# A decoder layer on eight cores: linear attention by token halves of four heads, with the first half's norm, queries and cross-attention steps placed among the second half's work

## Chip, cores and metric

One Trainium2 chip, all 8 cores. Every core computes one batch element of its own and exchanges nothing with the others. The metric is the device time of the slowest core in microseconds, as the median of several executions.

## What is computed

Per core `x` and `ctx` are 512 tokens of 256 channels, in f32. Three residual blocks, each followed by a layer norm:

```python
q, k, v = x @ w_qkv            # 16 heads of 64
gate = sigmoid(x @ w_gate)
q, k = elu(q) + 1, elu(k) + 1  # causal linear attention
out = sum_s<=t (q_t.k_s) v_s / (sum_s<=t q_t.k_s + 1e-6) * gate
x = layernorm(x + out @ w_out)
# cross-attention, 16 heads of 16, softmax over 512 context tokens
x = layernorm(x + softmax((x@W_q+b_q)(ctx@W_k+b_k)^T / 4) (ctx@W_v+b_v) @ W_o + b_o)
# spectral layer: FFT over channels, complex 256x256 weight, inverse FFT, bias
x = layernorm(x + real(ifft(fft(x) @ w)) + bias)
```

## The kernel before

Everything is written by hand: a stream of instructions for each engine, semaphores between them, and eight PSUM banks (T0, T1, PJ0, PJ1, S0, S1, OA, OB), each of which is "claimed" by TensorE only when its last reader has counted it as evacuated. The order of the work on an engine is the order of the code, and every engine works through its own list strictly in turn.

f32 precision on a fast matmul comes from splitting. Every operand of a projection is kept as a high part rounded to the matmul's f32 format (ScalarE, the copy of `split` at L669) and a low part, the difference (VectorE, L824). `three` (L319) issues three matmuls for each product: high by high, high by low, low by high.

The linear attention runs over eight **pairs** of heads, each over all 512 tokens in four blocks of 128 (`for p in range(PAIRS)` on every engine). A pair on TensorE is: scores of the four blocks in two row halves of the array (L392), keys by token (L398, three transposes), the next pair's query projection, the contributions to the running key-value states (L405), the next pair's key projection, the turn of the pair before (L413), two value-and-gate projections in most pairs (`values_gate`), and four `attend` calls (L426), the last three with a carried state. Every second pair adds the output projection of two pairs. VectorE masks (L847), sums states (L838, L840), finishes the elu (L829), makes the low part of the turned block (L815) and divides and gates (L854 to L861).

After the last pair come the first norm of all 512 tokens, the turn of the normed tokens, the query projection and the matrix of the spectral layer, which is folded into one 256x256 matrix (`spectrum` L459, `mix_matrix` L510).

The cross-attention keeps keys and queries as stacks: every operand as three bf16 parts, six products of parts (`TERMS`), 16 rows each, so 96 rows of the array for a head, plus two rows that carry the negated row maximum of each query. SyncE puts these stacks together with small transfers (L223, twelve for the keys, twelve for the queries). There are two kinds of work on them:

- 64 **row units** (`scores_by_query`, L537): one matmul of 512 columns gives 128 queries of one head against all keys, and VectorE takes its maximum (L960). Each group of four heads and 256 tokens needs eight of them before its maxima can go into the stack.
- 32 **key steps** (`STEPS`): four matmuls of 256 columns (L561) for 128 keys, four heads and 256 queries, two exponentials on ScalarE (L781), and `weigh` (L572), which multiplies by the values in four column tiles of the array.

Twenty row units run ahead of the first key step (`AHEAD`), and two more in every key step until they are used up in step 21. The attention output of the first 256 tokens is turned, projected and normed in steps 22 to 28. Behind the last step stands a tail: the second half's projection, norm, spectral layer, norms and the stores.

## Time and profile before

| | |
|---|---|
| median of 3 runs | 228.09 us (227.85 to 228.4) |
| profiled execution, its own time | 228.72 us |
| its span on the slowest core (core 2) | 226.9 us |
| spans of all cores | 219.6 to 226.9 us |
| TensorE matmul busy | 201.2 us, 89% |
| TensorE weight load busy | 142.2 us, 63% |
| VectorE busy | 146.8 us, 65% |
| ScalarE busy | 110.6 us, 49% |
| GpSimd busy | 27.3 us, 12% |
| transfers | 13.51 MB, 60 GB/s over the span |

The span is from the first to the last instruction of the slowest core; the time has 1.8 us more around it. Busy time of TensorE includes matmuls that wait in its pipeline, so the share alone does not say that the array was at its peak, and below full clock the same matmuls take longer and count as more busy time.

### The profile page before, as it was taken

Reading aid. Unit: us, or ns where it says so; the run is one execution under the profiler, and the core shown is the slowest. Engines: PE = TensorE matmul, PEld = TensorE weight load, DVE = VectorE, ACT = ScalarE, POOL = GpSimd, SP = SyncE. Lnnn points to the kernel's source line nnn. Section 1 sums busy time; section 2 is a strip of 40 time slices with the busy share of each in tenths; the row PEclk is TensorE's granted clock in tenths of the full one; section 3 lists DMA queues with packets and bytes.
Section 4 is the critical chain, followed back from the end, with each engine's and each line's share of the span. In section 5 each row is a group of like instructions: output and inputs, shape, how many; then the busy total and the mean of one; then the engine's idle time right before and its main releaser. Section 6 shows DMA issues by size and latency. Waiting matters only on the chain.

```text
span 226.9 us, 3764 instructions; the slowest of 8 cores (219.6 to 226.9 us)
## 1 busy us (share of the span) xinstructions
PE 201.2 (89%) x1436; PEld 142.2 (63%) x1436; DVE 146.8 (65%) x349; ACT 110.6 (49%) x220; POOL 27.3 (12%) x28
## 2 busy tenths in 40 slices
PE   0765899999999999999999985989999999999960
...
DVE  1322385887876776585865464799789898362284
...
PEclk9996999999999999999999999555999999999997
...
GB/s 136 255 158 340 198 139 48 1 3 1 11 84 0 79 119 155 19 17 217 3 1 0 0 3 81 58 12 71 60 1 0 4 5 4 1 0 3 0 0 92
DMA packets 8769, 13.51 MB, mean 60 GB/s; under 512 B 1200, under 2 KB 6000, under 8 KB 8752
## 3 DMA queue, kind: packets, MB, share of 16 engines
...
q0 software_dynamic: 128, 0.26, 1.3%
...
q14 instruction: 6, 0.05, 0.1%
q10 hardware_dynamic: 144, 0.00, 0.0%
...
## 4 chain that ended last, share of the span: by engine, by line
PE 70%; DVE 13%; DMA 7%; ACT 4%; SPq 2%; issue 2%; ACTq 0%; DVEq 0%
PE ps_PJ L319 18%; PE ps_OA L572 8%; DMA arena<-in_w_vg 6%; PE ps_T L561 5%; PE ps_S L537 4%; PE ps_S L392 4%; DVE rowmax L960 4%; PE ps_T L319 3%; PE ps_OB L426 3%; PE ps_OA L426 3%; PE ps_PJ L459 2%; PE ps_PJ L561 2%; PE ps_S L319 2%; DVE state L840 2%; PE ps_PJ L537 2%
## 5 line engine op out<-in xcount | busy, mean ns | idle before, releaser
L960 DVE TENSOR_REDUCE rowmax<-ps_S 128x1 f32<-128x512 f32 x43 | 28.2, 684 | 6.5 <-PE ps_S L537 5.9
L781 ACT ACTIVATE arena<-ps_T 128x512 f32<-128x512 f32 x43 | 24.8, 595 | 9.9 <-PE ps_T L561 9.8
L537 PE MATMUL ps_S<-keys_area,arena 96*128 96x512 bf16 x43 | 19.7, 467 | 3.4 <-DMA arena<-arena 2.6
L572 PE MATMUL ps_OA<-arena,v 128*32 128x256 f32 x256 | 20.9, 398 | 0.2 <-ACT arena L774 0.2
L561 PE MATMUL ps_T<-arena,keys_area 98*128 98x256 bf16 x86 | 16.8, 284 | 0.0
L672 ACT ACTIVATE arena<-ps_PJ 128x512 f32<-128x512 f32 x16 | 9.6, 597 | 13.3 <-PE ps_PJ L319 13.1
L960 DVE TENSOR_REDUCE rowmax<-ps_PJ 128x1 f32<-128x512 f32 x21 | 14.4, 684 | 1.4 <-PE ps_PJ L537 0.8
L319 PE MATMUL ps_PJ<-ta_hi,wqk_hi 128*128 128x512 f32 x32 | 14.1, 439 | 0.6 <-DVE wqk_lo L824 0.6
L781 ACT ACTIVATE arena<-ps_PJ 128x512 f32<-128x512 f32 x21 | 12.5, 596 | 3.6 <-PE ps_PJ L561 3.5
L829 DVE SCALAR_TENSOR_TENSOR arena<-arena 128x512 f32<-128x512 f32 x16 | 11.0, 690 | 3.8 <-ACT arena L673 3.6
L561 PEld LDWEIGHTS ps_T<-arena,keys_area 98*128 98x128 bf16 x86 | 7.7, 102 | 8.0 <-issue 6.2
L319 PE MATMUL ps_PJ<-ta_hi,wqk_lo 128*128 128x512 f32 x32 | 12.6, 394 | 0.0
L290 POOL MEMSET keys_area<- 2x8192 bf16 x1 | 6.9, 6920 | 46.9 <-DVE wqk_lo L824 46.9
L319 PE MATMUL ps_PJ<-ta_lo,wqk_hi 128*128 128x512 f32 x32 | 12.6, 392 | 0.0
L847 DVE TENSOR_TENSOR arena<-ps_S,ident_mask 128x512 f32<-128x512 f32 x16 | 10.3, 684 | 2.7 <-PE ps_S L392 2.7
L682 ACT ACTIVATE arena<-ps_T 128x384 f32<-128x384 f32 x8 | 3.9, 490 | 15.7 <-PE ps_T L398 15.7
L572 PEld LDWEIGHTS ps_OA<-arena,v 128*32 128x32 f32 x256 | 5.1, 109 | 9.5 <-issue 8.3
L537 PEld LDWEIGHTS ps_S<-keys_area,arena 96*128 96x128 bf16 x43 | 4.3, 103 | 10.0 <-DVE rowmax L960 5.9
L677 ACT ACTIVATE v<-ps_PJ 128x256 f32<-128x256 f32 x10 | 3.8, 384 | 13.5 <-PE ps_PJ L319 13.5
L319 PE MATMUL ps_PJ<-wvg_hi,ta_hi 128*128 128x512 f32 x20 | 8.7, 434 | 1.7 <-DVE arena L829 1.7
L319 PE MATMUL ps_S<-tb_hi,wx_hi 128*128 128x512 f32 (+1 forms) x8 | 3.8, 475 | 7.1 <-DVE wx_lo L824 7.1
L537 PE MATMUL ps_PJ<-keys_area,arena 96*128 96x512 bf16 x21 | 9.9, 472 | 0.0
...
## 6 DMA issues: line engine op xcount, KB each, us to landing
keys_area<-arena SPq DMA_DIRECT2D x12, 128.0 KB, 5.8
...
keys_area<-in_w_vg SPq DMA_DIRECT2D x2, 512.0 KB, 15.0
keys_area<-in_w_qk SPq DMA_DIRECT2D x2, 512.0 KB, 15.8
arena<-in_w_out SPq DMA_DIRECT2D x2, 512.0 KB, 3.9
...
```

Of the source, the lines that this page charges most:

```text
L290: pool.memset(ks[STACK:STACK + 2], 1.0).then_inc(filled, 1)
L319: last = pe.matmul(out, lhs[i], rhs[j], start=start and n == 0, stop=stop and n == 2, skip_group_check=True)
L392: last = pe.matmul(ps[SB[h]][:, ch], k1[hd, p % 2, ch], q1[hd, p % 2, ch], start=True, stop=True)
L426: last = pe.matmul(o[:, h * V1:(h + 1) * V1], sT[:, h, ch], v1[:, (p // 2) % 2, c, 2 * (p % 2) + h, :], start=(c == 0 and h == 0), stop=Tr ...
L537: pe.matmul(ps[bank][:], qs[0:STACK, h, t * P:(t + 1) * P], ks[0:STACK, h, :], start=True, stop=True).then_inc(full_dve[bank], 1)
L561: last = pe.matmul(ps[bank][:, e * HALF:(e + 1) * HALF], ks[0:STACK + 2, h, kt * P:(kt + 1) * P], qs[0:STACK + 2, h, u * HALF:(u + 1) * HA ...
L572: last = pe.matmul(ps[OA][32 * j:32 * j + 32, 0:HALF], v2[:, kt, 4 * (grp % 4) + j, :], probs[:, n % 2, j, :], start=(kt == 0), stop=(kt = ...
L672: act.activation(e_part[:, side, :], ps[PJ[side]][:], ACT.Exp)
L781: act.activation(probs[:, n % 2, 2 * jj:2 * jj + 2, :], ps[bank][:].rearrange("p (h t) -> p h t", h=2), ACT.Exp).then_inc(evacuated[bank], 1)
L829: dve.scalar_tensor_tensor(dst, e_part[:, side, :], 1.0, r_part[:, side, :], ALU.min, ALU.add).then_inc(evacuated[PJ[side]], 1)
L847: dve.tensor_tensor(sT[:, h, :].rearrange("p (c t) -> p c t", c=NT), ps[SB[h]][:].rearrange("p (c t) -> p c t", c=NT), causal.unsqueeze(1) ...
L960: dve.tensor_reduce(dst, ps[bank][:], X, ALU.max).then_inc(evacuated[bank], 1)
```

## The change

**Linear attention.** A unit is now four heads (a quad) of one token half (256 tokens, two blocks) instead of two heads of all tokens. Eight units: four of the first half, then four of the second. `within` and `carried` keep the states. Each unit makes its own two value-and-gate projections, its output projection follows one unit later into bank T1, and `add_projected` adds the residual on VectorE. The second half's `x_turned` replaces the first's in `ta_hi`, `ta_lo` (piece XTB).

**What stands among the second half.** The first half's norm in unit 4 (`NORM_IN`, on VectorE without a root), its queries in unit 5, four row units in unit 6 and two in unit 7, which has no next unit to project for. The second half's last output projection, norm and queries, and the spectral matrix, are placed into key steps 0 to 12.

**Cross-attention.** Two f32 parts instead of three bf16 parts, so three products, 48 rows (50 with the maxima). Two heads lie at partitions 0 and 64 (`SIDES`), and a row unit is now two matmuls, one in each half of the array's rows, into two banks, with two maxima: 32 row units of two heads. Rows 0 to 15 use S0 and S1 alone; from 16 on they rotate over S0, S1 and T1. A key step is four matmuls in two halves of rows, alternating.

**Loads.** The order begins with what unit 0 needs. Seven of the low parts (`LOWS_POOL`) go from VectorE to GpSimd. The keys' stacks are 24 transfers instead of 12, and the queries' 12 instead of 24.

The diff, cut to its core:

```diff
-TERMS = [(0, 0), (1, 0), (2, 0), (0, 1), (1, 1), (0, 2)]
...
+TERMS = [(0, 0), (1, 0), (0, 1)]
```
```diff
+        HIGHS = (XTA, QK0A, QK0B, VG0, CTX, KEY, VALUE, QK1, VG1, OUT0, QK2, VG2, OUT1, QK3, VG3, XTB, OUT2, QO, OUT3)
+        LOWS_DVE = (XTA, QK0A, QK0B, VG0, CTX, KEY, VALUE, QK1, QK2, QK3, XTB, QO)
+        LOWS_POOL = (VG1, OUT0, VG2, OUT1, VG3, OUT2, OUT3)
+        HIGHS_AFTER_UNIT = {0: (QK2, VG2), 1: (OUT1, QK3, VG3), 2: (XTB, OUT2), 3: (QO, OUT3)}
+        LOWS_AFTER_UNIT = {0: QK2, 1: QK3, 2: XTB, 3: QO}
+        QK, VG, OUT = (QK0B, QK1, QK2, QK3), (VG0, VG1, VG2, VG3), (OUT0, OUT1, OUT2, OUT3)
...
         STEPS = [(grp, kt) for grp in range(NG) for kt in range(NT)]
-        UNITS = NG * 8
-        AHEAD = 20
-        MAXIMA_AFTER = {8 * grp + 10: grp for grp in range(NG)}
+        ROW_UNITS = NG * 4
+        ROWS_AT = {0: 6, 1: 7, 4: 10, 5: 11, 6: 12, 7: 13, **{n: n + 8 for n in range(8, 24)}}
+        ROWS_BESIDE_SPECTRUM = ((8, 9), (14, 15))
+        MAXIMA_AT = {2: 1, 6: 2, 8: 3, 12: 4, 16: 5, 20: 6, 24: 7}
         TURN_STEPS = {4 * grp + 5: grp for grp in range(NG - 1)}
```
```diff
+            load(QK3, CTX)
+            load(VG3, KEY, VALUE)
+            def term_rows(n, m):
+                return slice(m * ROWS + n * HD, m * ROWS + (n + 1) * HD)
+            sp.wait_ge(filled, 6)
+            for bank in TB:
+                sp.wait_ge(evacuated[bank], VALUES_USE[bank])
+            for m in range(SIDES):
+                sp.wait_ge(key_low, m + 1)
+                for dst, first, end in zip(ks_parts, KEYS_FROM, KEYS_FROM[1:]):
+                    heads = slice(first * HD, end * HD)
+                    for n, (part, _query_part) in enumerate(TERMS):
+                        src = (keys_high[heads, m], keys_low[m][heads])[part]
+                        sp.dma_start(dst[term_rows(n, m)].bitcast(F32), src.bitcast(F32)).then_inc(keys_stacked[m], 16)
+                    ones_at = dst[m * ROWS + STACK:m * ROWS + STACK + 2].rearrange("p j (n t) -> p (j n) t", t=P)
+                    sp.dma_start(ones_at.bitcast(F32), ones_pair[:].unsqueeze(1).to_broadcast([2, (end - first) * NT, P])
+                                 ).then_inc(keys_stacked[m], 16)
```
```diff
+            for n in LOWS_POOL:
+                wait_high(pool, n)
+                pool.tensor_tensor(pieces[n][1], pieces[n][2], pieces[n][0].bitcast(F32), ALU.subtract
+                                   ).then_inc(low_by_pool, 1)
```
```diff
+            def scores_by_query(k):
+                u, j, t = row_unit(k)
+                if k % (2 * PER_SIDE) == 0:
+                    for m in range(SIDES):
+                        if u == 0:
+                            pe.wait_ge(keys_stacked[m], KEYS_IN_PLACE)
+                        pe.wait_ge(queries_stacked[u][m], QUERIES_IN_PLACE)
+                banks = row_banks(k)
+                for bank in banks:
+                    claim(bank)
+                row_use[k] = [(bank, uses[bank]) for bank in banks]
+                for m, bank in enumerate(banks):
+                    r = rows_of(m, STACK)
+                    pe.matmul(ps[bank][:], qs[u][r, j, (t % 2) * P:(t % 2 + 1) * P], ks_of(j, r, slice(0, T)),
+                              start=True, stop=True).then_inc(full_dve[bank], 1)
```
```diff
+            for i in range(1, UNITS):
+                scores(i)
+                keys_by_token(i)
+                if i < LAST:
+                    project_side(i + 1, 0)
+                turn_gated(i - 1)
+                if i == QUERIES_IN:
+                    turn_x1(0, T0)
+                if i == FIRST_MAXIMA_IN:
+                    scores_by_query(0)
+                if i == LAST:
+                    max_rows(0, T0)
+                contributions(i)
+                if i < LAST:
+                    project_side(i + 1, 1)
+                if i == FIRST_MAXIMA_IN:
+                    scores_by_query(1)
+                if i == LAST:
+                    scores_by_query(4)
+                    attend(i, 0)
+                out_project(i - 1)
+                if i == QUERIES_IN:
+                    project_queries(0, T0)
+                if i < LAST:
+                    values_gate(i + 1, 0, PJ0)
+                    attend(i, 0)
+                if i == FIRST_MAXIMA_IN:
+                    scores_by_query(2)
+                if i < LAST:
+                    values_gate(i + 1, 1, PJ1)
+                else:
+                    scores_by_query(5)
+                attend(i, 1)
+                if i == FIRST_MAXIMA_IN:
+                    scores_by_query(3)
```
```diff
             for n, (grp, kt) in enumerate(STEPS):
                 if kt == 0:
-                    pe.wait_ge(mrow_landed[grp % 2], 32 * (grp // 2 + 1))
-                for jj in range(2):
-                    scores_by_key(n, jj)
-                    query_unit(AHEAD + 2 * n + jj)
-                    if jj == 1 and n > 0:
-                        weigh(n - 1)
+                    pe.wait_ge(mrow_landed[grp % 2], 64 * (grp // 2 + 1))
+                scores_by_key(n)
+                if n in ROWS_AT:
+                    scores_by_query(ROWS_AT[n])
+                if n > 0:
+                    weigh(n - 1)
                 if n in TURN_STEPS:
                     turn_back(TURN_STEPS[n])
-                if n in (TURN_ATT, TURN_FIRST):
+                if n in MAXIMA_AT:
+                    max_rows(MAXIMA_AT[n], OB)
+                if n == TURN_GATED:
+                    turn_gated(LAST)
+                if n == PROJECT_GATED:
+                    out_project(LAST)
+                if n == TURN_X1:
+                    turn_x1(1, T1)
+                if n == PROJECT_QUERIES:
+                    project_queries(1, T1)
+                if n in SPECTRUM_AT:
+                    spectrum(SPECTRUM_AT[n])
+                if n == MIX_AT:
+                    mix_matrix()
+                if n == TURN_ATT:
```
```diff
+            for i in range(1, UNITS):
+                mask()
+                if i < LAST:
+                    elu(i + 1, 0)
+                low_pair(T1, OG_HALF)
+                if i == QUERIES_IN:
+                    low_pair(T0, X1_HALF)
+                if i == FIRST_MAXIMA_IN:
+                    row_maxima(0)
+                if i == LAST:
+                    max_rows(0, T0)
+                sum_states(i)
+                if i < LAST:
+                    elu(i + 1, 1)
+                if i == FIRST_MAXIMA_IN:
+                    row_maxima(1)
+                if i == LAST:
+                    row_maxima(4)
+                    gated(i, 0)
+                add_projected(i - 1)
+                if i == QUERIES_IN:
+                    low_queries(0, T0)
+                if i == NORM_IN:
+                    first_norm(0)
+                if i < LAST:
+                    gated(i, 0)
+                if i == FIRST_MAXIMA_IN:
+                    row_maxima(2)
+                if i == LAST:
+                    row_maxima(5)
+                gated(i, 1).then_inc(og_ready, 1)
+                if i == FIRST_MAXIMA_IN:
+                    row_maxima(3)
+                if i in LOWS_AFTER_UNIT:
+                    split(LOWS_AFTER_UNIT[i])
             for n, (grp, kt) in enumerate(STEPS):
-                for jj in range(2):
-                    query_unit(AHEAD + 2 * n + jj)
+                if n in ROWS_AT:
+                    row_maxima(ROWS_AT[n])
```

(`first_norm` is two BN_STATS on SBUF, the variance, three Newton steps and the scaling. `max_rows` turns the eight maxima of a group of four row units. Those of group 0 are turned in unit 7.)

TensorE before, from the end of the last pair to the first row units (`arena` and `keys_area` hold the stacks). The spectral matrix, the turned x1, 24 query matmuls (left out here) and the rest of the matrix all stand ahead of the first row unit:

```order
L459 MATMUL ps_PJ1<-arena 128x256 x4
L510 MATMUL ps_OA<-arena,land 128x256 x4
L325 MATMUL ps_T0<-ident_mask,xw 128x128 x2
L325 MATMUL ps_T1<-ident_mask,xw 128x128 x2
L325 MATMUL ps_OB<-ident_mask,xw 128x128 x2
L325 MATMUL ps_T0<-ident_mask,xw 128x128 x2
...
L510 MATMUL ps_OA<-arena,land 128x256 x4
L537 MATMUL ps_S0<-keys_area,arena 128x512
L537 MATMUL ps_S1<-keys_area,arena 128x512
L537 MATMUL ps_PJ1<-keys_area,arena 128x512
...
L545 MATMUL ps_OB<-ident_mask,rowmax 4x128 x2
```

TensorE now, in unit 6, the next to last (turn of unit 5, row unit 0, row unit 1, row units 2 and 3, then the scores of unit 7; what lies between is left out):

```order
L497 MATMUL ps_T1<-ident_mask,arena 128x128 x4
L552 MATMUL ps_S0<-wx_hi,wqk_hi 128x512
L552 MATMUL ps_S1<-wx_hi,wqk_hi 128x512
L466 MATMUL ps_OB<-v1,arena 64x65 x4
...
L552 MATMUL ps_S0<-wx_hi,wqk_hi 128x512
L552 MATMUL ps_S1<-wx_hi,wqk_hi 128x512
...
L552 MATMUL ps_S0<-wx_hi,wqk_hi 128x512
L552 MATMUL ps_S1<-wx_hi,wqk_hi 128x512
...
L552 MATMUL ps_S0<-wx_hi,wqk_hi 128x512
L552 MATMUL ps_S1<-wx_hi,wqk_hi 128x512
L441 MATMUL ps_S0<-arena 128x128
```

Four row units have moved into the linear attention. Each claims S0 and S1, and so do the unit's own scores and those of the next unit.

TensorE now, key step 3: the step's four matmuls, `weigh`, and the first half of the spectral matrix with row units 8 and 9:

```order
L679 MATMUL ps_PJ1<-wqk_hi,wx_hi 128x256
L693 MATMUL ps_OA<-arena,v2 32x256 x4
L650 MATMUL ps_OB<-raw 128x256 x4
L552 MATMUL ps_S0<-ks_rest,wqk_hi 128x512
L552 MATMUL ps_S1<-ks_rest,wqk_hi 128x512
L650 MATMUL ps_OB<-raw 128x256 x4
L552 MATMUL ps_S0<-ks_rest,wqk_hi 128x512
L552 MATMUL ps_S1<-ks_rest,wqk_hi 128x512
```

What stood ahead of the first row unit before now stands between row units.

VectorE now, key steps 2 to 4: the second half's residual, its norm (of its 16 rows the first and the last two are shown) and the maxima of row units 8 and 9:

```order
L1094 TENSOR_TENSOR xw<-ps_T1,xw 128x512
L1149 BN_STATS bn6<-xw 128x6 x2
...
L1137 SCALAR_TENSOR_TENSOR rs_m<-mv,rs_y 128x2
L1154 TENSOR_SCALAR xw<-xw,mv,rs_y 128x256
L1178 TENSOR_REDUCE rowmax<-ps_S0 128x1
L1178 TENSOR_REDUCE rowmax<-ps_S1 128x1
L1178 TENSOR_REDUCE rowmax<-ps_S0 128x1
L1178 TENSOR_REDUCE rowmax<-ps_S1 128x1
```

Before, the one norm of all 512 tokens stood ahead of all 64 maxima; now 16 of them are taken ahead of the second half's norm, and 48 behind it.

## Rows read from the trace of the kernel before

**Rows 1.** The page, part 2: busy tenths and clock in 40 slices of 5.67 us.

```profile
PE   0765899999999999999999985989999999999960
...
DVE  1322385887876776585865464799789898362284
...
PEclk9996999999999999999999999555999999999997
```

**Rows 2.** Stages: stretch, length, busy PE, PEld, DVE, ACT, POOL, clock, DMA share, GB/s.

```profile
0.00:33.56 33.56, 21.37 (x84) 16.54 (x85) 12.14 (x15) 16.72 (x30) 13.24 (x19) 0.95 0.74 201
33.56:122.40 88.84, 87.11 (x685) 74.58 (x686) 63.87 (x158) 36.82 (x73) 6.92 (x1) 1.00 0.26 51
122.40:142.30 19.90, 16.26 (x100) 13.86 (x99) 10.06 (x32) 10.92 (x22) 3.11 (x6) 1.00 0.10 26
142.30:154.20 11.90, 11.13 (x24) 2.46 (x25) 10.99 (x19) 0.50 (x2) 4.03 (x3) 0.50 0.15 38
154.20:169.50 15.30, 15.30 (x115) 6.86 (x114) 13.05 (x24) 10.05 (x20) 0.00 (x0) 0.84 0.17 42
169.50:197.80 28.30, 28.30 (x255) 14.22 (x252) 22.27 (x43) 20.03 (x42) 0.00 (x0) 1.00 0.01 3
197.80:210.80 13.00, 12.74 (x127) 6.75 (x126) 5.97 (x24) 9.85 (x21) 0.00 (x0) 1.00 0.00 1
210.80:226.90 16.10, 8.96 (x54) 6.98 (x54) 8.48 (x37) 5.74 (x12) 0.00 (x0) 0.91 0.09 33
```

**Rows 3.** Chain of waits: start us, us, what (PE work of pairs and steps).

```profile
52.34 1.09 PE ps_S L392 x16
...
59.80 0.39 PE ps_OA L426 x4
60.47 0.39 PE ps_OA L426 x4
...
63.60 2.88 PE ps_PJ L319 x24
...
124.69 1.73 PE ps_PJ L459 x8
...
161.98 0.57 PE ps_OA L572 x8
```

**Rows 4.** Timeline of VectorE, 143.5 to 149 us: row maxima back to back.

```profile
144.17 0.68 DVE L960 TENSOR_REDUCE rowmax<-ps_PJ 128x1 f32<-128x512 f32 x1
144.76 1.28 DVE L960 TENSOR_REDUCE rowmax<-ps_S 128x1 f32<-128x512 f32 x2
```

**Rows 5.** Timeline, VectorE: low part after a turn, then first and last piece of one gating.

```profile
77.78 0.16 DVE L854 TENSOR_SCALAR den<-ps_OB 128x4 f32<-128x4 f32 x1 [1.22 <-PE ps_OB L426]
...
78.76 0.43 DVE L861 SCALAR_TENSOR_TENSOR arena<-gates,arena 128x256 f32<-128x256 f32 x1
...
84.67 0.69 DVE L815 TENSOR_TENSOR tb_lo<-ps_T,tb_hi 128x512 fp32r<-128x512 f32 x1
```

**Rows 6.** Timeline, VectorE: a norm without root, first and last piece.

```profile
198.04 0.76 DVE L873 BATCH_NORM_STATS2 bn<-ps_S 128x6 f32<-128x256 f32 x2 [2.06 <-PE ps_S L319]
...
201.29 0.99 DVE L900 TENSOR_SCALAR xw<-ps_S,mv,rs_y 128x256 f32<-128x256 f32 x2
```

**Rows 7.** Transfers by issue: KB each, median us from issue to landing.

```profile
keys_area<-arena SPq DMA_DIRECT2D x12, 128.0 KB, 5.8
...
arena<-in_w_vg SPq DMA_DIRECT2D x1, 512.0 KB, 14.1
```

**Rows 8.** Timeline: one split beside a POOL operation, one without.

```profile
26.43 2.03 POOL L287 TENSOR_TENSOR arena<-arena 128x512 bf16<-128x512 f32 x1
...
27.59 0.19 PEld L319 LDWEIGHTS ps_PJ<-ta_lo,wqk_hi 128*128 128x128 f32 x1
...
29.46 1.22 DVE L824 TENSOR_TENSOR wqk_lo<-land,wqk_hi 128x1024 fp32r<-128x1024 f32 x1
```

**Rows 9.** Groups of instructions, ScalarE: the exponential of a key step.

```profile
L781 ACT ACTIVATE arena<-ps_T 128x512 f32<-128x512 f32 x43 | 24.8, 595 | 9.9 <-PE ps_T L561 9.8
```

1296 lines of the change are left out of this document (665 added, 631 removed).

## The prediction

> **What bounds the kernel now.** I read the 40 slices first [rows 1]. TensorE is busy nearly everywhere and its clock is full, except for three slices in the middle (from about 142 us) where it is half. The stages say why [rows 2]. From 33.6 to 122.4 the eight pairs run on TensorE: 87.1 of 88.8 us busy at full clock. From 122.4 to 142.3 the norm, the queries and their stacks pass in series, 19.9 us. From 142.3 to 154.2 twenty row units run alone: VectorE is busy 11.0 of 11.9 us, TensorE at clock 0.50. The 32 key steps take 15.3, 28.3 and 13.0 us (steps 0 to 7, 8 to 23, 24 to 31), and the tail 16.1. So there are two bounds: TensorE in the pairs and steps, and VectorE's maxima where nothing else runs. The change aims at the 31.8 us between pairs and steps. It has to put their work somewhere else.
>
> **Unit prices.** A pair's scores cost 1.09 us, an attended block 0.67 (0.39 for the first), 24 matmuls of 256 columns 2.88, half of the spectral product 1.73, `weigh` 0.57 [rows 3]. So 512 columns cost 0.24. Row maxima start 0.59 apart (144.17 to 144.76) [rows 4], so a row unit of two heads costs VectorE 1.2. A low part costs 0.69, one gating 1.4 from first to last piece [rows 5], a norm without root 4.3 [rows 6]. Two exponentials at 0.6 make 1.2 per step on ScalarE [rows 9].
>
> **Step 1: until unit 1 begins, 38.5 us.** Unit 0 needs 1.25 MB ahead of it, and keys and values 1 MB more. The only row for a comparable load, the value-and-gate weights as sixth load after 1.5 MB, lands 14.1 us after issue [rows 7]. I put the last piece of unit 0's own weights at 12, the keys' and values' at 17 to 18. From there it is a chain: two splits, keys and values on TensorE (5.8), both parts of the keys (2.8), a split, four additions, state sums (4), attend and the projections for unit 1 (10). That gives 38.5, when pair 0 before began at 33.6 [rows 2] but with a pair's worth less work done. The 24 key transfers hold the SyncE queue: the twelve before landed after a median of 5.8 us each [rows 7], and an issue of the kind took 0.60 [rows 3], so keys are in place at about 47. VectorE waits for that in unit 1 just where it would arrive. I cost this at nothing; without that cover it is 3 us.
>
> **Step 2: units 1 to 5, 65.8 us.** TensorE's work in a unit: scores 1.1, projections 2.9, value and gate 2.9, output 1.4, blocks 2.4, turns and contributions 1.3, together 12.0. No product is saved by the halves: each count per kernel is the one of before. The output projection now waits for the low part, behind the elu on VectorE; I add 0.5. Five units make 62.5. The first half's norm (4.3 on VectorE) stands ahead of unit 4's gatings; VectorE has about 8 us of 12.5 in a unit, so only 0.8 shows. Queries add 2.5 in unit 5: a turn, twelve matmuls (1.44), a wait.
>
> **Step 3: units 6 and 7, 29.5 us.** Row units 0 to 3 use S0 and S1 alone, and so do `scores` and `attend`. TensorE waits for VectorE at each: row unit 1 behind the maxima of 0 (1.2), the second block behind those of row unit 2, queued behind addition and gating (1.0), the next scores behind those of 3, queued behind the last gating (2.3), and the matmuls themselves 1.0. So unit 6 is 12.5 + 5.3 = 17.8. Unit 7 projects nothing, and VectorE's list sets it: masks, low part, maxima, states, two gatings, addition, 11.7. The steps begin at 38.5 + 65.8 + 29.5 = 133.8, where they began at 154.2 before: **20.4 us won**.
>
> **Step 4: key steps 0 to 7, 28.0 instead of 15.3 us.** Row units 6 to 15 cost VectorE 12, and low parts, addition, norm, gating, query parts, maxima and one division 10 more. The norm stands ahead of row 8's maxima, and row unit 9 needs row 8's banks, so TensorE stands still in step 3. TensorE itself has 3.5 for each spectral product, 2.9 for output and queries. Both are near full, and one bank pair joins them in series: 22 us of VectorE and 6 of waits.
>
> **Step 5: key steps 8 to 23, 26.5 instead of 28.3 us.** VectorE: 1.2 for the maxima and 0.2 for divisions and group maxima, 1.5 with gaps. ScalarE: 1.2 + 0.2. TensorE: `weigh` 0.57, turns 0.2, row unit and key matmuls each two times 0.24 us if the two halves of the array take turns, 0.24 if they run together. The nearest row is the pair's scores, the same two row halves: 16 records of 128 columns in 1.09, where 8 of 256 without halves take 1.73 [rows 3], a factor of 0.63. So 0.3 each, and 1.4 a step, below VectorE. 16 × 1.5 = 24, and 2.5 for the rest of the spectral matrix in step 12.
>
> The Trainium skill ("TensorEngine Tiling (Array Packing)", PSUM Bottleneck) warns that tiling speeds up the array but not what empties PSUM. Rows 2 agree so far that VectorE already had 22.3 of 28.3 us in these steps. By it the halved matmuls bring little, as in the sum.
>
> **Step 6: steps 24 to 31 and tail, 17.2 + 16.1.** Before, the first half's turn and projection lay in steps 22 and 23; they now lie in 24 and 25: 3.0 us move, and the norm of 4.3 is awaited in step 28 after 3.3 us of steps, 1.2 more. 13.0 + 4.2 = 17.2. The tail is the same.
>
> **Low parts on GpSimd.** A split beside a GpSimd operation took 1.94 us, and 1.22 without [rows 8]. Seven such splits: 0.7 each lies in VectorE's spare time of the units and costs nothing; without that cover it is 5. The skill ("SBUF — State Buffer", the shared port pair) calls the pair an exclusive lock for VectorE operations with two SBUF inputs, so each elu and gating could wait for a whole split. The row shows 0.7 of wait beside a GpSimd operation of 2.0. With the whole 2.0 in the first unit, where there is no spare time, the sum would be 2 higher.
>
> **Sum.** 38.5 + 65.8 + 29.5 + 28.0 + 26.5 + 17.2 + 16.1 = 221.6 us of span against 226.9. The profiled execution took 228.7, 1.8 more than its span, and the median of the runs is 0.6 below it. 221.6 + 1.8 − 0.6 = **222.8 us**, 2.3% faster. About 0.2% is what a measurement of this kernel can tell from no change.
>
> **Rivals.**
> 1. *Better overlap.* My 6 us of waits in step 4 and 5.3 in unit 6 are counted as if VectorE never caught up. The floor is VectorE's own time: 22 us in step 4. If most of both goes: 213. For it: TensorE's slack in the pairs is only 1.7 us, so it drives well. Against: S0 and S1 are single.
> 2. *The halves take turns.* Row unit and keys cost 0.48 each: 1.73 a step, 0.23 above VectorE, 16 steps 3.7, and 1.6 in steps 0 to 7. 222.8 + 5.3 = 228, no change. Against it the factor of 0.63.
> 3. *The clock falls in the key steps* and it ends slower. TensorE is now fed by VectorE there, with pauses in each step. In 142.3 to 154.2 it was at clock 0.50 (1.2 GHz) behind just this feeder, and over steps 0 to 7 it averaged 0.84 [rows 2]. A step at that level costs 2 × 1.4 = 2.8, 1.3 more than 1.5. Five steps at it eat the 5.3 us; eight give 222.8 + 10.4 = 233. The skill ("TensorE: Matmul & The Clock Gate") has it too that pauses between bursts bring the lower level back. Against it: `weigh` and keys keep TensorE at work for most of each step, as in steps 8 to 23 before, at 1.00.
> 4. *Little is moved.* Only 6 of 32 row units stand in the linear attention. If their queries' stacks land late, unit 6 waits: 2 to 4 us, 226. It lies within the first forecast's range.
>
> **Chances.** The sum as it stands, 217 to 227: 0.5. Rival 1: 0.2. Rival 2: 0.15. Rival 3: 0.15. Faster: nearly all of the first (0.49), rival 1, four tenths of rival 2 and a little of rival 3 (0.03): 0.78. Same: 0.05. Slower: 0.17, mostly rival 3. The range leaves out half of rival 3 and the lowest of rival 1: 211 to 231. It holds the bounds of step 5 (TensorE 1.25 to 1.73 a step) and of the start (2 us to either side).
>
> **What would show it.** The scores of unit 1 begin at 37 to 40 us. Scores in units 1 to 5 follow each other by 12.3 to 13. In unit 6 TensorE waits for maxima three times, and the unit lasts 17 to 19. The first key step begins at 131 to 137. In steps 8 to 23 VectorE is above nine tenths, a step lasts 1.5 to 1.6 and the clock is 1.00. Row unit pairs are 0.3 apart on TensorE. Steps 24 to 31 last longer than before. Wrong it would be if the steps began after 145, if a step lasted 1.7 or more, or if the clock stood below 0.9 over the steps.

## The result, and the profile after

The changed kernel takes **252.29 us** (median of 4 runs, 250.92 to 255.09) and the kernel before, run beside it, 227.97. The ratio is 1.108 (95% interval 1.094 to 1.122): 11% slower, where 2.3% faster was forecast. The time lies far outside the range of 211 to 231. In some executions the cores of one die ran at a lower clock than the others, or the whole took over 1.5% more than the fastest: the ratios leave these out, the medians here and below do not, and a "counted" execution is one that is not left out.

First the page of the changed kernel: the 40 slices of its slowest core, 6.2 us each. `PE` is TensorE, `DVE` VectorE, `ACT` ScalarE and `POOL` GpSimd.

```profile
span 249.1 us, 4009 instructions; the slowest of 8 cores (244.2 to 249.1 us)
PE   0599667989899899989577799799398999798971
DVE  1466573766665887566643457656354189655174
PEclk9999999999999999999975559769655799999998
```

Before, three slices of 40 showed the low clock [rows 1]. Now slices 21 to 32 hold it most of the time. Mean granted clock of the eight cores: 0.894 to 0.924. On this core, 0.902 means that about 49 of 249 us were spent at 1.2 GHz instead of 2.4, if every slow moment was at that level: (1 − 0.902) × 249 / 0.5.

The stages of the same core (columns as in [rows 2]):

```profile
core 3: us, PE busy (x) PEld busy (x) DVE busy (x) ACT busy (x) POOL busy (x), PEclk, DMA share, GB/s
37.75:106.11 68.36, 64.04 (x546) 58.03 (x545) 45.03 (x106) 31.54 (x65) 10.67 (x6) 1.00 0.25 59
122.00:124.00 2.00, 0.37 (x2) 0.06 (x2) 1.78 (x6) 0.00 (x0) 0.00 (x0) 1.00 0.00 0
124.00:126.00 2.00, 1.27 (x14) 1.30 (x16) 0.59 (x1) 0.00 (x0) 0.00 (x0) 0.75 0.00 0
126.00:128.00 2.00, 2.00 (x13) 1.66 (x12) 1.29 (x2) 0.39 (x1) 0.00 (x0) 0.50 0.00 0
128.00:132.00 4.00, 1.31 (x13) 0.50 (x11) 2.88 (x6) 0.85 (x2) 0.00 (x0) 0.93 0.02 6
132.00:142.46 10.46, 8.93 (x38) 8.14 (x38) 3.17 (x7) 0.00 (x0) 0.00 (x0) 0.50 0.00 0
142.46:160.00 17.54, 15.34 (x97) 9.11 (x96) 11.99 (x34) 7.00 (x13) 0.00 (x0) 0.79 0.01 1
160.00:166.00 6.00, 6.00 (x39) 3.12 (x36) 3.70 (x8) 3.53 (x7) 0.63 (x1) 0.50 0.00 0
166.00:177.00 11.00, 7.97 (x53) 5.64 (x52) 5.55 (x10) 3.87 (x8) 0.65 (x1) 0.96 0.53 74
178.00:197.00 19.00, 17.78 (x86) 9.22 (x87) 7.76 (x14) 5.86 (x12) 0.00 (x0) 0.51 0.00 1
198.00:215.00 17.00, 16.41 (x164) 7.61 (x164) 15.42 (x30) 13.76 (x28) 1.27 (x1) 1.00 0.01 4
```

Read the busy share and the clock together. A stretch in which TensorE stands (0.37 busy of 2.00, then 1.31 of 4.00, then 7.97 of 11.00) is followed each time by one in which it is busy at 0.50. There a busy TensorE is a slow one. From 178 to 197 it is busy 17.8 of 19 us and looks like the bound, while VectorE, which was to be the bound of these steps, works 7.8. Not every wait does this: in units 1 to 5 (37.75 to 106.11) waits of 1.27, 1.08, 1.05 and 0.92 us left the clock at 1.00.

What TensorE waited for ahead of these stretches (timeline of TensorE: start, duration, and in brackets the idle time before it and what ended it):

```profile
124.73 1.88 PE L441 MATMUL ps_S<-arena 64*128 64x128 f32 x16 [2.36 <-DVE rowmax L1178]
132.06 0.77 PE L484 MATMUL ps_OA<-carried,arena 128*128 128x130 f32 x2 [2.75 <-DVE rowmax L1178]
```

and the chain of waits up to row unit 16, the first of the second half:

```profile
166.35 0.38 ACT raw L885
...
166.75 0.56 SPq L331
...
169.17 0.62 SPq L322
...
172.77 5.39 DMA wqk_lo<-raw
...
178.25 0.76 PE ps_T L552
```

Four issues for the third group's maxima (L331) are ahead of six for the query stack (L322) in SyncE's queue, 6 us of issuing. Then the last transfer takes 5.4. TensorE stood for 4.1 us.

With the boundaries of the stages read from where scores and key matmuls begin, forecast and trace stand so. The last column is combofit, the last experiment but one, on its fastest core:

| stage, us | forecast | after, core 3 | combofit, core 3 |
|---|---|---|---|
| until unit 1 | 38.5 | 37.8 | 38.2 |
| units 1 to 5 | 65.8 | 68.4 | 65.5 |
| unit 6 | 17.8 | 18.6 | 18.7 |
| unit 7 | 11.7 | 17.7 | 9.1 |
| key steps 0 to 7 | 28.0 | 31.3 | 28.2 |
| key steps 8 to 23 | 26.5 | 41.1 | 30.8 |
| key steps 24 to 31 | 17.2 | 18.1 | 18.3 |
| tail | 16.1 | 16.1 | 16.1 |
| span | 221.6 | 249.1 | 224.8 |

Of the 27.5 us, 23.9 lie in unit 7 and key steps 0 to 23, the stages with the low clock. The other 3.6 are small misses spread over the rest.

The columns need care, as "after" is the slowest core and combofit's the fastest. From unit 6 on the eight cores of combofit take the same times within 0.3 us. They differ ahead of it: unit 1 begins at 38.2 us on core 3 and at 41.7 on core 5, the slowest, whose clock averages 0.89 over the first 42 us (1.00 on core 3); units 1 to 5 take 65.5 and 66.1. In the changed kernel unit 1 begins between 35.8 (core 0) and 39.8 us (core 4).

### The profile page after: what moved, and what is told of

It is laid out like the page before. It is cut to its first block, busy times and chain, and to the rows that moved or that the text cites. A ratio compares the mean times of both kernels' runs of the same rounds, so it can differ in the third digit from the quotient of the medians.

```text
span 249.1 us, 4009 instructions; the slowest of 8 cores (244.2 to 249.1 us)
## 1 busy us (share of the span) xinstructions
PE 204.9 (82%) x1524; PEld 153.7 (62%) x1524; DVE 145.5 (58%) x339; ACT 105.0 (42%) x211; POOL 23.7 (10%) x25
## 4 chain that ended last, share of the span: by engine, by line
PE 61%; DVE 22%; DMA 5%; ACT 5%; issue 4%; SPq 2%; DVEq 0%; ACTq 0%
PE ps_PJ L389 16%; PE ps_T L389 7%; PE ps_OA L693 7%; DVE rowmax L1178 4%; PE ps_PJ L679 3%; PE ps_OA L487 3%; DMA raw<-in_w_qk 3%; DVE arena L1083 3%; PE ps_S L552 3%; PE ps_OB L662 3%; PE ps_OB L487 3%; DMA wqk_lo<-raw 2%; PE ps_S L441 2%; PE ps_OB L484 2%; PE ps_T L497 1%
## 5 line engine op out<-in xcount | busy, mean ns | idle before, releaser
L1178 DVE TENSOR_REDUCE rowmax<-ps_S 128x1 f32<-128x512 f32 x53 | 34.5, 684 | 13.6 <-PE ps_S L552 13.0
L969 ACT ACTIVATE arena<-ps_PJ 128x512 f32<-128x512 f32 x43 | 24.4, 594 | 25.0 <-PE ps_PJ L679 24.7
L389 PE MATMUL ps_PJ<-ta_hi,wqk_hi 128*128 128x256 f32 x64 | 20.1, 314 | 12.6 <-DVE wqk_lo L1034 11.6
L389 PEld LDWEIGHTS ps_PJ<-ta_hi,wqk_hi 128*128 128x128 f32 x64 | 12.7, 198 | 13.8 <-DVE wqk_lo L1034 12.1
L841 ACT ACTIVATE arena<-ps_PJ 128x512 f32<-128x512 f32 x16 | 9.6, 598 | 25.6 <-PE ps_PJ L389 25.6
L1040 DVE SCALAR_TENSOR_TENSOR arena<-arena 128x512 f32<-128x512 f32 x16 | 12.5, 782 | 12.8 <-ACT arena L842 12.8
L389 PE MATMUL ps_PJ<-ta_lo,wqk_hi 128*128 128x256 f32 x64 | 18.5, 289 | 0.0
L389 PE MATMUL ps_PJ<-ta_hi,wqk_lo 128*128 128x256 f32 x64 | 18.4, 288 | 0.0
L969 ACT ACTIVATE arena<-ps_T 128x512 f32<-128x512 f32 x21 | 12.5, 595 | 3.9 <-PE ps_T L679 3.7
L389 PEld LDWEIGHTS ps_PJ<-ta_lo,wqk_hi 128*128 128x128 f32 x64 | 12.8, 200 | 0.0
L389 PEld LDWEIGHTS ps_PJ<-ta_hi,wqk_lo 128*128 128x128 f32 x64 | 12.7, 198 | 0.0
L389 PE MATMUL ps_PJ<-wvg_lo,ta_hi 128*128 128x512 f32 x28 | 11.1, 395 | 0.0
L389 PE MATMUL ps_PJ<-wvg_hi,ta_lo 128*128 128x512 f32 x28 | 11.1, 395 | 0.0
## 6 DMA issues: line engine op xcount, KB each, us to landing
raw<-in_w_vg SPq DMA_DIRECT2D x4, 512.0 KB, 12.5
```

The lines of the kernel that those rows point to most:

```text
L389: last = pe.matmul(out, lhs[i], rhs[j], start=start and n == 0, stop=stop and n == 2, skip_group_check=True)
L841: act.activation(e_part[:, side, :], ps[PJ[side]][:], ACT.Exp)
L969: act.activation(probs[:, n % 2, 2 * m:2 * m + 2, :], ps[bank][:].rearrange("p (h t) -> p h t", h=2), ACT.Exp, scale=QUERY_SCALE).then_inc ...
L1040: dve.scalar_tensor_tensor((q1, k1)[side][:, i % 2, :], e_part[:, side, :], 1.0, r_part[:, side, :], ALU.min, ALU.add).then_inc(evacuated[ ...
L1178: dve.tensor_reduce(rowmax[:, 4 * u + j // 2, t % 2, at_col:at_col + 1], ps[bank][:], X, ALU.max).then_inc(evacuated[bank], 1)
```

## The experiments

The theory after the result: **a wait of TensorE costs its own length and a stretch at 1.2 GHz behind it.** The rivals: the waits and VectorE's list set the time and the clock only goes along; or the series of norm, queries and stack has its own length. "Idle matmuls" below are matmuls of 512 columns on weights that are long in place, into a bank that is free at that time. Nothing reads them, and at full clock each takes 0.24 us; they are there to show what the clock costs. "First weigh" is the first `weigh` on TensorE, and "steps 0 to 8" run from it to that of step 8; 35.4 us by this measure are 31.3 in the table above. Where no core is named, the figures of stages are those of the slowest core of the profiled execution, and of core 3 in **again**.

**again**: no edit.

> The changed kernel unaltered, as the base of the comparisons on this chip. Every theory: 251 to 255 us, about 1.11 of the kernel before.

252.04 us (ratio 1.117, 1.108 to 1.125). Unit 7 up to the first weigh 20.3 us, steps 0 to 8 35.3, steps 8 to 16 23.3, steps 16 to 24 14.0. This is the base, read from core 3. The cores are not alike: steps 8 to 16 take 23.2 or 23.3 us on three of them and 20.1 to 20.3 on five, where the clock is back before the spectral matrix (3.7 us instead of 6.8 on core 3).

**fill16**: idle matmuls where the query stack is awaited; the wait itself stays.

```diff
 def scores_by_query(k):
+    if u == 1 and k % (2 * PER_SIDE) == 0:
+        keep_busy(banks[0], 16)
     ... wait for queries_stacked, claim the banks, two matmuls
```

> Sixteen idle matmuls of 512 columns (0.24 us each at 2.4 GHz, 3.8 us in all) stand ahead of row unit 16, in the 4.1 us in which TensorE waits for the second half's query stack; nothing reads them, and the row unit starts when it did. Clock theory (a pause of TensorE brings the 1.2 GHz stretch that follows it): the stretch from 178 to 197 us is at 2.4 GHz, eight or nine steps last 1.57 instead of 2.2 us and the rest of the spectral matrix 3.5 instead of 6.4, together 7 to 9 us less, about 245. Rival, the wait itself and VectorE's list set the steps and the clock only goes along with them: no change, 251 to 255, the key steps 8 to 16 still above 2 us.

246.26 us, ratio 1.088. Steps 8 to 16 went to 17.2 or 17.3 us on every core, from 23.3 on three and from 20.2 on five; the stages from unit 1 to there moved by under 1 us in the median of the cores:

```profile
core 6: us, PE busy (x) PEld busy (x) DVE busy (x) ACT busy (x) POOL busy (x), PEclk, DMA share, GB/s
170.00:180.00 10.00, 9.80 (x54) 6.85 (x50) 4.80 (x9) 2.61 (x5) 0.00 (x0) 1.00 0.57 82
180.00:195.00 15.00, 13.57 (x118) 7.34 (x110) 9.73 (x19) 8.46 (x18) 1.27 (x1) 1.00 0.01 2
```

Nothing that anyone waits for came earlier, TensorE only had something to do meanwhile, and 3.0 to 6.1 us went, by core. So this stretch is a price of the clock, apart from the wait's length. It is less than the 7 to 9 expected; the total of about 245 held.

**fillall**: idle matmuls also ahead of unit 7's waits and of row units 9 and 15.

> As fill16, and idle matmuls also ahead of unit 7's scores (9), its two attended blocks (12 and 8) and row units 9 and 15 (16 and 6), where TensorE waits for row maxima. Clock theory: unit 7 from 17.7 to 12 to 14 us, key steps 0 to 7 from 31.3 to 28, steps 8 to 23 as in fill16: 236 to 241 us. Rival, VectorE's list sets unit 7 and steps 0 to 7 whatever the clock: no less than fill16, and up to 4 us more from idle matmuls that outlast a wait.

244.17 us, ratio 1.072, above the 236 to 241. The clock was 0.96 to 1.00. Unit 7 fell from 20.3 to 16.0 us, as expected. Steps 0 to 8 stayed at 34.9 on seven cores (39.0 on the slowest): the clock theory failed there in this form. It was open whether VectorE sets them or the idle matmuls themselves do.

This run is the nearest to the clock alone. With the waits left in and filled, the median of the cores' spans fell from 247.9 to 237.8 us at clock 0.99 (237.6 and 238.1 in the two counted executions), so about 10 us were the clock. Core 0 kept a clock of 1.000 and still spans 234.9 us, 13 more than the forecast: at full clock the waits and the longer steps remain.

**mix8**: the rest of the spectral matrix (16 matmuls, needed anyway) from step 12 to step 8, ahead of row unit 16.

```diff
-MIX_AT = 12
+MIX_AT = 8
     scores_by_key(n)
-    if n in ROWS_AT:
+    if n in ROWS_AT and n != MIX_AT:
         scores_by_query(ROWS_AT[n])
     if n == MIX_AT:
         mix_matrix()
+        scores_by_query(ROWS_AT[n])
```

> The rest of the spectral matrix (16 matmuls, 3.5 us at 2.4 GHz) moves from step 12 to step 8, ahead of row unit 16, so that work that is needed anyway stands in the wait for the query stack. Clock theory: the wait falls from 4.1 to under 1 us, the slow stretch behind it goes, and step 12 loses its 6.4 us of matmuls and the 7.2 us in which VectorE stood: 10 to 13 us less, 239 to 242. Rival, where waits are only moved: 3 to 4 us less (the wait's own length), 248 to 250, with a slow stretch still there.

246.28 us (240.77 to 247.1), 6 us less; the one counted execution is the 240.77, within the 239 to 242 expected, but one is too few for a ratio. Steps 8 to 16 went from 23.3 to 12.2 us (the matrix, 3.7 us, now stands ahead of this stretch), and steps 0 to 8, which end behind it, from 35.3 to 36.0 on core 3 and to 38.8 on the slowest core. Both together are 10.4 us less on core 3, and 7 on the cores that had the matrix at full clock before: more than the 3 to 4 that the rival allows. Core 3 spans 237.0 us, the slowest core 245.3, which had a new slow stretch in steps 24 to 31 (18.3 instead of 13.8 us). The matrix took 3.7 us, and 6.3 in the changed kernel at the low clock:

```profile
174.73 3.72 PE L662 MATMUL ps_OB<-raw 128*128 128x256 f32 x16 [0.97 <-DVEq L1187]
```

**spec7**: the two spectral products from steps 3 and 7 into unit 7's waits.

```diff
+    if i == LAST: spectrum(0)      # into PJ0, ahead of scores(7)
     scores(i)
...
     scores_by_query(4)
+    spectrum(1)                    # into PJ1, ahead of the first attended block
```

> The two spectral products (3.5 us each at 2.4 GHz) move from key steps 3 and 7 into unit 7, into banks PJ0 and PJ1 that are free there: one ahead of the scores, where TensorE waits 2.4 us for row maxima, one ahead of the first attended block, where it waits 2.8. Row units 8, 9, 14 and 15 stay in steps 3 and 7. Clock theory: with work that is needed in both waits unit 7 goes from 20.3 us (scores of unit 7 to the first weigh) to 16 or 17, as with idle matmuls, and TensorE has 7 us less in steps 0 to 7; these stay at 33 to 35 us by VectorE's chain, and row unit 16 still waits for the query stack with a slow stretch behind it: 246 to 249. Rival, TensorE's own work sets steps 0 to 7: they lose the 7 us as well, 240.

252.52 us, ratio 1.121: nothing won. Unit 7 up to the first weigh fell from 20.3 to 17.9, its scores began 1.2 later, and steps 0 to 8 went from 35.3 to 36.5, with 7 us less for TensorE to do. That is above the 246 to 249 of the clock theory and far from the rival's 240. Step 3 shows why: the spectral product had been the cover of the wait behind the norm.

```profile
core 6: us, PE busy (x) PEld busy (x) DVE busy (x) ACT busy (x) POOL busy (x), PEclk, DMA share, GB/s
151.00:157.00 6.00, 1.48 (x16) 0.95 (x8) 4.54 (x21) 0.85 (x2) 0.00 (x0) 0.94 0.00 1
157.00:163.00 6.00, 5.02 (x31) 2.25 (x30) 3.82 (x6) 2.93 (x6) 0.00 (x0) 0.50 0.00 0
```

TensorE works 1.5 of 6 us and the next 6 are at 0.50. Work taken off TensorE became a wait, and the wait a slow stretch. TensorE's own work was not the bound of these steps. TensorE's timeline has this wait at 4.5 us, ended by row maxima that stand behind the norm on VectorE.

**spec7mix8**: both.

> The edits of spec7 and mix8 together, if they are independent: the changed kernel less 4 us in unit 7 and less 10 us in steps 8 to 15, about 238, granted clock above 0.96. If the wait for the query stack is longer now than the 3.5 us of matmuls put into it, because steps 5 to 7 went faster, part of the slow stretch comes back: 240 to 244.

247.76 us, ratio 1.099 (1.064 to 1.135): above both estimates. Steps 8 to 16 took 12.2, but steps 0 to 8 39.1, and the slowest core had a slow stretch in steps 24 to 31 as well (18.2 instead of 13.8 us).

**chain**: on top, the second half's chain one to two steps earlier.

```diff
-TURN_GATED, PROJECT_GATED, TURN_X1, PROJECT_QUERIES = 0, 2, 5, 6
+TURN_GATED, PROJECT_GATED, TURN_X1, PROJECT_QUERIES = 0, 1, 3, 4
-for grp in range(3): stack_maxima(grp)
+for grp in range(2): stack_maxima(grp)
 stack_queries(1)
```

> On top of spec7mix8 the second half's chain (output projection, norm, turn of x, queries, stack) is called one to two steps earlier (projection in step 1, turn in 3, queries in 4), row units 8 and 9 stand in steps 2 and 3, and the query stacks are ahead of the third group's maxima in SyncE's queue. Theory of the chain (steps 0 to 7 are set by one series through VectorE and the query stack, not by the sum of any engine's work): steps 0 to 7 go from 35 to 28 to 30 us, total about 232 to 234. Rival, VectorE's sum is the bound (22 us forecast, all of it must pass before row unit 16): steps 0 to 7 stay above 33 us and the total within 1 us of spec7mix8.

243.11 us, ratio 1.080. Steps 0 to 8 took 38.3 us against 39.1, not the 28 to 30 expected: the theory of the chain failed. In the profiled executions 4.4 us of the difference are the slow stretch in steps 24 to 31, which the slowest core of chain doesn't have. In the median of the cores' spans chain is 1.9 us faster (238.5 and 240.4).

**chainlows**: on top, two low parts ahead of the second gating.

> On top of chain the high parts of the third and fourth query-and-key weights stand ahead of the value-and-gate copies on ScalarE, and their low parts ahead of the second gating on VectorE. Theory: units 1 and 2 lose the waits of 1.3 and 1.1 us ahead of the next unit's queries, 2.3 us less in all. Rival: the wait moves to the turn of the gated block, which stands behind the second gating, and nothing is won.

241.70 us, ratio 1.072. Units 1 and 2 took 12.57 and 12.32 us instead of 13.85 and 13.65, 2.6 less, as expected. As much was lost ahead of them. The first of the two low parts now stands on VectorE ahead of the elu that empties PJ1, the bank that TensorE needs next, and TensorE waits for it; first chain (core 3), then chainlows (core 4):

```profile
38.10 0.47 PE L389 MATMUL ps_PJ<-wvg_hi,ta_hi 128*128 128x512 f32 x1 [0.41 <-DVE arena L1046]
...
37.78 0.76 PE L389 MATMUL ps_PJ<-wvg_hi,ta_hi 128*128 128x512 f32 x1 [2.16 <-DVE arena L1049]
```

Unit 1 began at 35.0 to 39.7 us in chain and at 37.0 to 42.2 in chainlows, by core, and the median of the cores' spans is 238.5 and 238.6 us. So in the spans nothing was won, which is nearer the rival, though the wait moved to another place than the rival said. Every kernel below that holds this edit (chainfill, best and its three offshoots, combo, combofit, comboreal) has this later start.

**rowspj**: on the changed kernel, one line.

```diff
 def row_banks(k):
+    if k in (4, 5):
+        return PJ
```

> The changed kernel with one edit: row units 4 and 5, which stand in unit 7, use PJ0 and PJ1, which no projection needs there any more, instead of S0 and S1, which the masks and attended blocks use. Theory (the single pair S0 and S1 makes TensorE wait behind VectorE's list): the waits of 2.8 and 1.5 us ahead of unit 7's attended blocks go, the first key step begins 4 to 6 us earlier, total 246 to 248. Rival: VectorE's list, which has the same two row units in the same places, sets unit 7, and the waits only move to the first steps: 251 to 253.

246.83 us, ratio 1.089. As expected, both waits ahead of unit 7's attended blocks went, and the total is within the 246 to 248. Unit 7 up to the first weigh took 14.1 us (13.4 to 13.6 on the other cores) instead of 20.3. A real edit shows where the two waits came from: row units shared the one pair of banks that masks and attended blocks use, while PJ0 and PJ1 lay idle in the last unit. How the 6.2 us divide is open: with these waits left in and filled (fillall), 4.3 us went.

**lowsdve**: GpSimd's seven low parts on VectorE again.

> The changed kernel with the seven low parts of GpSimd on VectorE again, at the ends of the units' lists. Theory that they cost nothing on GpSimd and that VectorE has about 4 us of spare time in a unit: each unit of 1 to 3 gets 2 to 3 us more VectorE work and TensorE waits for the low parts, 3 to 6 us slower, 255 to 258. Rival, that VectorE's operations beside GpSimd's are held up by as much as the splits take (2.05 and 1.77 us for a gating and an elu that take 0.4 and 0.7): the start gains 2 to 3 us and the total is 249 to 251.

252.21 us over six executions, of which one counts, at 249.75. The 3 to 6 us more of the first theory did not come. The rival's 249 to 251 is neither shown nor excluded: units 1 to 5 took 67.7 instead of 68.4 us, and unit 1 began at 37.1 us in the median of the cores, 38.7 in again and 37.7 in the changed kernel's own trace.

**chainfill**: chainlows with idle matmuls in the remaining waits.

> chainlows with idle matmuls where TensorE still waits for VectorE or a stack: ahead of unit 7's second attended block (6), row units 9 (15) and 11 to 13 (3 each), and ahead of the rest of the spectral matrix (4). Clock theory: granted clock 0.98 or more; output, queries and the matrix at 2.4 GHz save 1.4, 1.4 and 2.5 us and the weighs of steps 0 to 7 3 more, 231 to 235. Rival, VectorE's chain sets steps 0 to 7: their 38 to 40 us fall by less than 3, 239 to 242.

238.47 us, ratio 1.052, clock 0.96 to 0.99, above the 231 to 235. Steps 0 to 8 36.2 instead of 40.4 on the slowest core, and 33.7 instead of 37.8 in the median of the cores, more than the rival's 3.

**best**: chainlows with other banks.

> chainlows with row units 4 and 5 in PJ0 and PJ1, the second spectral product in T0, the second half's turn, projection, turn and queries in OB instead of T1 (which the row units' ring of three banks uses too), and the norm behind row unit 8's maxima. Theory of the banks (TensorE waits in steps 0 to 7 because a row unit's two banks come free one by one behind VectorE's list): steps 0 to 7 from 40 to 32 to 34, unit 7 3 us less, 231 to 234. Rival, the series of norm, turn, queries and stack has its own length whatever the banks: 238 to 241.

238.52 us, ratio 1.053: the rival's 238 to 241. Steps 0 to 8 took 36.0 or 36.1 us on all cores, where chainlows had 40.3 on three and 37.7 on five, so 1.6 to 4.3 less instead of the 6 to 8 that the theory of the banks gave. The wait for the norm stayed (3.4 us), and the clock fell behind it.

**bestfill**, **quartermax** and **shortnorm** share a base. They ask what sets steps 0 to 8 once TensorE is kept at work.

> best with idle matmuls where TensorE still waits: 3 each in steps 1, 2 and 4 to 7, 14 ahead of the turn that waits for the norm (3.4 us), 4 ahead of the rest of the spectral matrix. Clock theory: granted clock above 0.98, steps 0 to 7 from 36 to 30 to 32 us, total 232 to 235. Rival, VectorE's chain: steps 0 to 7 at 35 or more, total 237 to 239.

> bestfill, but row units 6 to 15 take the maximum over 128 of their 512 columns, so that the attention's shift is not the row maximum there: VectorE is relieved of about 20 times 0.4 = 8 us between the first key step and the eighth, and every row unit hands its banks back earlier. If the sum of VectorE's work sets steps 0 to 7, they get 7 to 8 us shorter; if the series of norm, turn, queries and stack does, less than 2.

> bestfill, but the second half's first norm makes one instead of three rounds of its reciprocal root, six operations of 0.2 us in series less: 1.2 us. If the series sets steps 0 to 7, the total falls by 1.2 us (to within what 3 rounds tell); if VectorE's sum does, by 1.2 as well, so together with quartermax: series alone, quartermax under 2 and shortnorm 1.2; sum alone, both in full; neither (TensorE and its idle matmuls), both near 0.

236.85, 236.62 and 237.26 us; ratios 1.052, 1.050 and 1.048. Bestfill lies above the clock theory's 232 to 235, and the other two do not differ from it beyond the noise. Steps 0 to 8: 34.5, 33.6 and 34.3 us. The same 30 us of bestfill (core 7) and then of quartermax (core 2):

```profile
141.00:171.00 30.00, 27.03 (x172) 16.18 (x170) 17.29 (x42) 11.09 (x24) 1.28 (x1) 0.94 0.20 28
...
141.00:171.00 30.00, 27.71 (x176) 16.79 (x174) 11.39 (x43) 11.50 (x25) 1.48 (x2) 0.94 0.20 28
```

VectorE lost 5.9 us of work, the third busy column, and the steps 0.9 us. The shorter norm gave 0.2. By the expectation, both near nothing means neither VectorE's sum nor the series. TensorE with its 36 idle matmuls (8.6 us) is what is left as the bound, by elimination; TensorE is busy 27.0 of 30 us here, at clock 0.94.

**combo**: mix8, rowspj and the earlier low parts, spectral products left in steps 3 and 7, and idle matmuls.

> mix8, rowspj and the earlier low parts of chainlows on the changed kernel, with the spectral products left in steps 3 and 7, and idle matmuls ahead of unit 7's scores (9), row units 9 (16) and 15 (6) and the rest of the matrix (4). If the gains add up (unit 7 6 us, steps 8 to 15 11 us, units 1 and 2 2.5 us) from 252: 232 to 235. If TensorE's spectral products in steps 3 and 7 are not hidden there at full clock: 237 to 240.

240.01 us, ratio 1.067 (1.057 to 1.077), above the 232 to 235. The median says little and the cores of the profiled execution say much:

```profile
core 0: 227.0 us, clock 0.997
core 3: 236.9 us, clock 0.950
core 5: 227.1 us, clock 0.997
```

One program, one execution, 10 us apart. The windows of core 0 and then of core 3 show where:

```profile
148.00:158.00 10.00, 9.38 (x80) 5.74 (x80) 7.33 (x14) 5.59 (x12) 1.29 (x1) 1.00 0.08 23
...
148.00:158.00 10.00, 8.48 (x56) 4.05 (x54) 6.03 (x11) 4.62 (x9) 0.80 (x1) 0.68 0.00 0
```

Steps 0 to 8 took 37.1 us on core 0 and 40.9 on core 3, steps 24 to 31 13.8 and 18.3, and unit 1 began at 37.0 and 38.6. TensorE's waits from the first key step to step 4 are the same on both (0.90, 0.49, 0.20 and 1.23 us on core 0; 0.91, 0.48, 0.20 and 1.23 on core 3), and the clock fell on core 3 alone. Core 0's timeline also shows the 16 idle matmuls ahead of row unit 9 ending 3.1 us after the row maxima that they were to bridge.

**combofit**: combo with idle matmuls cut to the waits, and a few where cores had fallen.

> combo with its idle matmuls cut to the waits that its trace shows: 4 instead of 16 ahead of row unit 9, 1 instead of 6 ahead of row unit 15, 2 instead of 4 ahead of the rest of the matrix, and 2 to 4 each in the places where the clock fell on some cores (ahead of the first key step, in steps 0, 1, 4 and 5, and ahead of the turns of steps 24 and 28). Clock theory: combo's undisturbed cores spanned 227.0 us, less 3.1 and 1.5 us of outlasting idle work: 222 to 224 us of span on cores that keep the clock, the sum that was forecast, and 226 to 232 us for the slowest core. Rival, that the order of work costs more than forecast even at full clock: no core below 226 us.

**231.41 us**, ratio 1.019 (1.014 to 1.025). The slowest core spans 229.1 us, within the 226 to 232 expected, and the fastest 224.8, just above the 222 to 224. The rival (no core below 226) is out. The forecast's 221.6 was worked out from the slowest core before, so 229.1 is the number to hold against it, 7.5 us more; the fastest core before spans 219.6:

```profile
core 3: 224.8 us, clock 0.996
core 5: 229.1 us, clock 0.974
```

```profile
122.00:134.00 12.00, 11.80 (x96) 9.01 (x94) 9.60 (x23) 3.03 (x7) 0.00 (x0) 1.00 0.00 1
134.00:168.00 34.00, 31.47 (x215) 20.09 (x214) 20.40 (x47) 14.50 (x30) 1.74 (x2) 1.00 0.18 25
168.00:194.00 26.00, 25.24 (x246) 12.17 (x244) 22.27 (x43) 19.31 (x42) 0.82 (x1) 1.00 0.01 3
```

**comboreal**: the same without any idle matmul.

> combofit without any idle matmul: mix8, rowspj and the earlier low parts on the changed kernel. If the three gains add up (6, 5 and 2.5 us less from 252): 237 to 240. The difference to combofit is what the clock still costs where only real work stands.

243.91 us, ratio 1.066 (1.056 to 1.076), above the 237 to 240. The two counted executions took 241.06 and 243.08 us. The distance to combofit is 12.5 us by the medians and 10.6 by the ratios. The idle matmuls are the only difference, so this is what the clock costs where only real work stands. It is the price on the slowest core: in the execution of 243.08 us the cores span from 226.8 us at clock 0.977 to 241.3 at 0.908, with 230.4 in the middle, where combofit's have 227.8.

No version beats the kernel before. Combofit comes closest, at 1.9% above it.

## Why the prediction was wrong

**The step that failed** is the price of a wait. Step 3 of the prediction forecast unit 6 nearly rightly (17.8 us, 18.6 measured). Of its three waits for maxima (1.2, 1.0 and 2.3) two came, 0.75 and 2.36 us, and a third of 0.72 was for the query stack. It costed them at their length. What follows them was left at 2.4 GHz: unit 7 at 11.7 us took 17.7, and 10 of its us were at 0.50. Unit 7 was put at the length of VectorE's list; TensorE's waits of 2.75 and 1.47 us in it, and what follows them, are not in the sum. Rivals 3 and 4 held the two parts of what came: stacks that land late (rival 4, forecast in unit 6, found at row unit 16) and the clock (rival 3, put at eight slow steps). They were priced apart, 2 to 4 us and 10, and rival 3 got 0.15, on the argument that `weigh` and key matmuls keep TensorE at work within a step. Within a step they do: from 198 to 215 the clock is 1.00. The clock fell at the seams that the prediction had itself listed, and stayed low through steps busy enough to look safe. [Rows 2] had shown this: clock 0.50 from 142.3 to 154.2, and still 0.84 over the busy steps behind it. The trace of the kernel before has a single wait of 2.63 us just ahead of it, up to which the clock is 1.00:

```profile
142.34 1.01 PE L537 MATMUL ps_S<-keys_area,arena 96*128 96x512 bf16 x2 [2.63 <-DMA arena<-arena]
```

The prediction read this stretch as TensorE fed by VectorE (rival 3) and did not look at the wait ahead of it. Two of its own signs of being wrong came: over steps 8 to 23 a step lasted 2.6 us on average (it named 1.7 or more), and over all steps the clock was 0.77 (it named below 0.9). The third did not: the steps began at 142.5 us, before its 145.

The Trainium skill ("TensorE: Matmul & The Clock Gate", HAM oscillation) describes this as short bursts of matmuls with waits between them, each wait throttling the next burst again. The trace agrees: waits of 2.36 us ahead of unit 7's scores and 2.75 in it, and half clock behind each.

**By the other steps:**

- *Until unit 1*: 38.5 forecast, 37.8 measured on core 3, 35.8 to 39.8 over the cores. The agreement is in part luck: the priced terms of the chain (5.8, 2.8, 4 and 10) come to 22.6 us, and from 17 or 18 us that is 40 or more before any split.
- *Units 1 to 5*: 65.8 and 68.4. The miss is a low part queued behind the second gating on VectorE: of the next unit's weights in units 1 and 2 (waits of 1.27 and 1.08 us), of the second half's `x_turned` in unit 3 (1.05). Two of them moved took 2.6 us off units 1 and 2 and put about as much ahead of unit 1 (chainlows).
- *Row units beside the pairs*: unit 6 takes 18.6 us, 6.3 more than a unit with nothing beside it (12.3, units 1 and 2 of combofit), where 5.3 were forecast. Its listed terms (1.2, 1.0, 2.3 and 1.0) come to 5.5. Four row units at 1.2 on VectorE [rows 4] are 4.8. They were not hidden, as forecast. In unit 7 the shared pair of banks cost 6 us, waits and slow stretch together. The prediction named the pair ("S0 and S1 are single") and gave it neither a wait in unit 7 nor a slow stretch.
- *Steps 0 to 7*: 28.0 forecast, 31.3 measured, 28.2 in combofit at full clock, with idle matmuls among the work. The forecast's reason, VectorE's 22 us and 6 of waits, is not confirmed: 5.9 us of VectorE's work removed changed little. That was in a kernel with idle matmuls; without them it wasn't tried.
- *Steps 8 to 23*: 26.5 and 41.1, the largest miss. At full clock a step without the matrix takes 1.64 us ((12.2 + 14.0) / 16) against 1.5 forecast, and combofit's 16 steps with the matrix take 30.8. So 10 us are the clock and the late stack, and 4 are terms that were small. The matrix costs 3.7 and was put at 2.5, though its 16 matmuls are 3.5 at the price of [rows 3], where 8 take 1.73. A row unit's pair holds TensorE for up to 0.43 and was put at 0.3. VectorE was to set the step; from 198 to 215 TensorE is busy 16.4 of 17 us and VectorE 15.4, so TensorE is the fuller of the two.
- *Low parts on GpSimd*: forecast at nothing. With them on VectorE the time did not rise, and whether it fell by up to 2 us is open (lowsdve). A VectorE operation was held for much longer than the 0.7 assumed (below). The 1.94 us that this 0.7 comes from is the following line of the kernel before, which starts together with the weight load shown in [rows 8]:

```profile
27.59 1.94 DVE L824 TENSOR_TENSOR wvg_lo<-keys_area,wvg_hi 128x1024 fp32r<-128x1024 f32 x1 [0.17 <-ACT wvg_hi L669]
```
- *Rival 2, halves in turn*: the two matmuls of a row unit start together (213.81 us both, in the timeline of the changed kernel), and `weigh` follows 0.32 us later at 210.51 and 0.43 later at 213.81, where two in turn would take 0.48 by the prediction's price. So the halves seem to overlap, by less than the factor taken. The step of 1.64 us lies between the forecast's 1.5 and this rival's 1.73, and no run tests the overlap by itself.
- *Rival 1*: no gain of this kind showed.

So the clock is a large part of the loss and not all of it. Of the way from 252 to 231 us, idle matmuls alone gave about 10 (fillall on the changed kernel), and the same again on top of the three real edits (combofit against comboreal). The three real edits alone, of banks, matrix and low parts, gave 8 us by the medians and 11 by the ratios; they took out waits together with the slow stretches behind them. With the clock kept from unit 6 on, by work that does nothing, the slowest core is still 7.5 us above the forecast, and the forecast gain of 2.3% is a loss of 1.9%. That the design would win with the waits gone was not shown: with real work alone the best was 238.5 us.
